# Turning the silu products on the matrix engine instead of by DMA, and attention scores as pairs of 64-row products, in a one-core attention and mixture-of-experts block

## The chip, the cores and the metric

One Trainium2 chip; the program runs on one core. The metric is the device time of one execution in microseconds (us). Engines: PE (TensorE; PEld are its weight loads), DVE (VectorE), ACT (ScalarE), POOL (GpSimd), SP (SyncE, which here only issues DMAs). A wait is on a semaphore that another instruction raises; each engine works through its own list in order.

## The reference

```python
x = x + xattn(layernorm(x), ctx, ctx, wq, wk, wv, wo, mask)  # x: 2 x 1024 x 256, ctx: 2 x 64 x 256
#   16 heads of 16; att = q k^T / sqrt(16), masked to -inf, softmax over 64 keys, times v, times wo^T
x = x + ffn(layernorm(x), w_router, w_gate, w_up, w_down)    # 8 experts, inner width 704
#   probs = softmax(z w_router^T); the two best experts of each token, weights divided by their sum
#   out = sum over its experts of weight * (silu(z w_gate^T) * (z w_up^T)) w_down^T
```

## The kernel before

**Attention.** The 2048 tokens are 16 tiles of 128, in G = 4 groups of GT = 4 tiles. The engines run a pipeline written out by hand: each has a loop over g (PE lines 1296 to 1325, ACT 705 to 733, DVE 917 to 939) whose body names the stages of groups g-3 to g+3 in a fixed order; of_group skips those that don't exist. In iteration g PE makes scores, turn_p (transposes of the shifted scores) and, for the group before, sum_heads, heads, spread and project. scores(g, j, c) (L1187, L1189) makes the scores of tile j for the 8 heads of half c in one PSUM bank: a float32 product with 128 rows of q against k_block, which is zero but for the 16 rows of each head, and a bfloat16 product that adds the mask. shift (L845, L849, DVE) takes the maximum of each head and subtracts it, turn_p (L1199) turns the result, exps (L650, ACT) makes the exponentials. The two banks of ps_s are released one by one: scores(g, j+1, 0) waits only for the shift of its own bank. add_x (L878) adds the attention's output to x and makes the statistics of the second norm; POOL makes the inverse root of these in some 16 small dependent steps (roots), ACT scales the rows (norm_z, L608), PE turns them (turn_z_rows, L1276) in the next iteration, and router and turn_logits follow. POOL's list has roots_x for groups 1 to 3 ahead of the first roots_z. Between these, ACT squares the expert weights (squares, L682) and makes the high float16 half of each (highs, L697), and DVE makes the low half (lows, L894).

**Routing.** Each token's two choices get slots in TILES = 39 tiles of 128 rows, each of one expert.

**Experts.** For tile t, POOL gathers the rows (L548), PE turns them (turn_z, L1357), ACT and DVE split them in two float16 halves (z_high L763, z_low L943). gate_up (L1372) makes 4 chunks of 352 columns in PSUM banks 0 to 3, 6 products each: chunks 0 and 1 are the gate, 2 and 3 the up part. ACT applies silu (L771), DVE multiplies (hidden, L1065) into hid, 128x704 float32. ACT copies hid to float16 rows (L781), DVE makes the low half (rows_low, L1080, L1081), and SP issues one DMA transpose (L420) of both halves into z_s or head_work, by turns. down (L1387 to L1391) multiplies the turned halves with the expert's w_down: 5 column blocks x 3 products, and two for the last block, of which the last, L1391, takes 64 rows. weigh (L1074) scales the result, POOL adds it to out with an indirect DMA (add_rows, L557), each after the one before has landed.

PE's order is gate_up(t), turn_z(t+1), down(t-2). The expert number is loaded into a register (expert_of, L1395) ahead of each gate_up and each down. In the first 8 tiles ACT and DVE also split w_down of one expert a tile (down_high L758, down_low L1086), and 2 halves of the last expert's gate weights. The token weights come from 32 small products (L1409) after gate_up(1); DVE copies them (L1107), and PE first waits for that (w_ready) ahead of down(0), after gate_up(2).

Of the kernel before, what the change touches and what calls it, by code (L numbers as in the profile page):

```python
# [57 lines left out]
LOOPS = (TILES - 3) // 2  # L58
ZS = 3
# [5 lines left out]
EARLY = E  # L65
# [7 lines left out]
def block_kernel(nc, x, ctx_t, mask, wq, wk, wv, wo, w_router, w_gu, w_dn, out):  # L73
    ctx = ExitStack()
    with ctx:
# [53 lines left out]
        def cut(words, region=None):  # L129
# [30 lines left out]
        hid = cut(I, region_b)  # L160
        h_rows = cut(2 * I, region_b).bitcast(F16).rearrange("p (s n) -> p s n", s=2)
# [31 lines left out]
        HP = 2 * IC - 1  # L193
        y_out = xn[:, 0:2]
        ht = [v.bitcast(F16).rearrange("p (c n) -> p c n", c=HP)
              for v in (z_s[:].rearrange("p a n -> p (a n)")[:, 0:I],
                        head_work[:, 0:I])]
# [49 lines left out]
        pg = psum[:, 0:4]  # L247
        ps_y = psum[:, 6]
# [18 lines left out]
        waited = sem("waited")  # L267
# [60 lines left out]
        hhi_ready = sem("hhi_ready")  # L328
        hlo_ready = sem("hlo_ready")
        h_turned = [sem(f"h_turned{i}") for i in range(2)]  # L330
# [61 lines left out]
        def _(sp):  # L392
# [31 lines left out]
        def _(pool):  # L424
# [155 lines left out]
            for t in range(ZS):  # L580
                gather(t)
# [3 lines left out]
            for t in range(ZS, ZS + 3):  # L585
                gather(t)
            pool.wait_ge(idx_ready, 2)
            for t in range(TILES):
                if t + ZS + 3 < TILES:
                    gather(t + ZS + 3)  # L590
                add_rows(t)
# [5 lines left out]
        def _(act):  # L597
# [38 lines left out]
            @of_group  # L636
            def move_q(g):
                act.wait_ge(q_prod, g + 1)
                if g >= 2:
                    act.wait_ge(s_prod, (g - 1) * GT)  # L640
# [4 lines left out]
            def exps(g, j, c):  # L645
                n = g * GT + j
                act.wait_ge(pt_prod, 2 * n + c + 1)
                if g:
                    act.wait_ge(o_prod, g * KC)
                act.activation(pt[:, 4 * c:4 * c + 4, j * P:(j + 1) * P],  # L650
                               ps_p[:, c].rearrange("p (a n) -> p a n", a=4), ACT.Exp).then_inc(pt_ready, 1)
# [53 lines left out]
            for g in range(-2, G + 2):  # L705
                exps(g - 1, 3, 0)
                exps(g - 1, 3, 1)
                move_z(g - 2)
                highs(g - 2, 0, 0)
                move_lt(g - 2)  # L710
                if g < G:
                    squares(g - 1, 1, 0)
                move_o(g - 1, 0)
                exps(g, 0, 0)
                move_o(g - 1, 1)
                highs(g - 2, 0, 1)
                move_x(g + 1)
                exps(g, 0, 1)
                if g < G:
                    squares(g - 1, 1, 1)  # L720
                    shorten(g - 1)
                highs(g - 2, 1, 0)
                exps(g, 1, 0)
                exps(g, 1, 1)
                if g < G - 1:
                    squares(g, 0, 0)
                    squares(g, 0, 1)
                highs(g - 2, 1, 1)
                move_q(g + 1)
                exps(g, 2, 0)  # L730
                norm_x(g + 2)
                exps(g, 2, 1)
                norm_z(g - 1)
# [32 lines left out]
            def act_tile(t, s, turn, last=False, prepare=None):  # L766
                for c in range(2):
                    act.wait_ge(gu_prod, 4 * t + c + 1)
                    act.wait_ge(hid_ready, 2 * t + FIRST)
                    act.sem_inc(waited, 1)  # L770
                    act.activation(gate[:, c * CW:(c + 1) * CW], pg[:, c, 0:CW], ACT.Silu,  # L771
                                   scale=inv_tile[:, bass.ds(t, 1)]).then_inc(gate_ready, 1)
                if not last:
                    act.wait_ge(gu_prod, 4 * t + 4)
                    z_high(t + 1)
                if prepare is not None:
                    down_high(prepare)
                act.wait_ge(hid_ready, 2 * t + 2 + FIRST)
                if turn is not None:
                    act.wait_ge(h_turned[s], 16 * turn)  # L780
                act.activation(h_rows[:, s, 0:I], hid, ACT.Copy).then_inc(hhi_ready, 1)  # L781
# [4 lines left out]
            for t in range(EARLY + 1):  # L786
                act_tile(t, t % 2, t // 2 if t > 1 else None, prepare=t if t < EARLY else None)
                if 0 < t <= KC:
                    high(E - 1, t - 1)
            with act.Fori(EARLY // 2, LOOPS) as r:  # L790
                act_tile(2 * r + 1, 1, r)
                act_tile(2 * r + 2, 0, r + 1)
            act_tile(TILES - 2, 1, LOOPS)
            act_tile(TILES - 1, 0, LOOPS + 1, last=True)


        @block.vector
        def _(dve):
# [40 lines left out]
            def shift(g, j, c):  # L839

                n = g * GT + j
                of_half = slice(HC * c, HC * (c + 1))
                dve.wait_ge(s_prod, 2 * n + c + 1)
                ps3 = ps_s[:, c].rearrange("p (h k) -> p h k", h=HC)
                dve.tensor_reduce(mx[:, j % 2, of_half], ps3, AX.X, ALU.max).then_inc(mx_ready, 1)  # L845
                dve.wait_ge(mx_ready, 2 * n + c + 1)
                if n >= 2:
                    dve.wait_ge(pt_prod, 2 * (n - 2) + c + 1)
                dve.tensor_tensor(s_buf[:, j % 2].rearrange("p (h k) -> p h k", h=H)[:, of_half], ps3,  # L849
                                  mx[:, j % 2, of_half].unsqueeze(2).broadcast_to([P, HC, S2]),  # L850
# [66 lines left out]
            for g in range(-2, G + 2):  # L917
                shift(g, 0, 0)
                lows(g - 3, 1, 0)
                shift(g, 0, 1)  # L920
                lows(g - 3, 1, 1)
                invert(g - 1)
                move_logits(g - 2)
                divide(g - 1, 0)
                shift(g, 1, 0)
                divide(g - 1, 1)
                lows(g - 2, 0, 0)
                shift(g, 1, 1)
                lows(g - 2, 0, 1)
                add_x(g - 1)  # L930
                stats_x(g + 3)
                shift(g, 2, 0)
                if g == G:
                    last_norm()
                if g < G:
                    move_norms(g - 1)
                shift(g, 2, 1)
                shift(g, 3, 0)
                shift(g, 3, 1)

# [119 lines left out]
            def hidden(t):  # L1060
                for c in range(2):
                    dve.wait_ge(gu_prod, 4 * t + 3 + c)
                    dve.wait_ge(gate_ready, 2 * t + c + 1 + FIRST)
                    dve.wait_ge(hlo_ready, t)
                    dve.scalar_tensor_tensor(hid[:, c * CW:(c + 1) * CW], pg[:, 2 + c, 0:CW],  # L1065
                                             uinv_tile[:, bass.ds(t, 1)], gate[:, c * CW:(c + 1) * CW],
                                             ALU.mult, ALU.mult).then_inc(hid_ready, 1)

            def weigh(t, s, turn):

                dve.wait_ge(y_prod, t + 1)
                if turn is not None:
                    dve.wait_ge(added[s], 16 * turn)
                dve.tensor_scalar(y_out[:, s], ps_y[:, 0:D], w_slot[:, bass.ds(t, 1)], None, ALU.mult)\  # L1074
                    .then_inc(y_ready, 1)

            def rows_low(t, s):
                at_last = (IC - 1) * P
                dve.wait_ge(hhi_ready, t + 1)
                dve.tensor_tensor(h_rows[:, s, I:I + IL], hid[:, at_last:], h_rows[:, s, at_last:I], ALU.subtract)  # L1080
                dve.tensor_tensor(h_rows[:, s, I + IL:], hid[:, 0:at_last], h_rows[:, s, 0:at_last],  # L1081
# [381 lines left out]
```

## Time and profile before

| | us |
|---|---|
| median of 3 runs (lowest, highest) | 433.26 (431.89, 434.73) |
| the profiled execution, whole | 431.43 |
| its span in the profile | 429.7 |
| granted TensorE clock, mean of the span | 0.939 of full speed |

The profile shows one execution, start and length of every instruction from the start of the span. "Idle before" is how long an engine had nothing to do ahead of an instruction, with the instruction that released it. Matmuls are pipelined: one product lasts longer than the distance to the next, so rates are read from start to start.

### The profile page before, as it was taken

To read this page: it belongs to the slowest core of one execution; us is meant where nothing else is said; L and a number is where in the kernel's file an instruction comes from. 1 tells how busy PE (TensorE), PEld (TensorE's weight loads), DVE (VectorE), ACT (ScalarE), POOL (GpSimd) and SP (SyncE) were. 2 spreads that over 40 slices of the span, in tenths; PEclk is the share of its full clock that TensorE was granted. 3 is DMA by queue.
4 is the path that set the end of the run, shared out by engine and by line. 5 is a ranking of instruction groups with operands and counts; after the bars stand their busy time and mean duration, and the time that the engine had idled before them with its cause. 6 is when DMAs were issued, how large, how long until landed. Compare 5 with 4: busy or idle time off the path is not lost.

```text
span 429.7 us, 8915 instructions
## 1 busy us (share of the span) xinstructions
PE 361.6 (84%) x2575; PEld 239.3 (56%) x2575; DVE 259.2 (60%) x522; ACT 210.3 (49%) x335; POOL 153.1 (36%) x249
## 2 busy tenths in 40 slices
PE   3799999999784312889999999999999999999960
PEld 2354566645543211467666766777667776677740
DVE  4777565887978778689766444544445444454410
ACT  1267568786664598475563434343343433334300
POOL 7332030040230045924444444344444444442221
PEclk9899999999999555899999999999999999999986
DMA  8996011020111690165458777575555665565620
GB/s 286 424 424 256 2 50 50 0 93 8 49 51 49 244 390 15 38 104 93 86 93 111 117 107 106 83 105 106 104 101 101 104 112 105 99 97 91 93 38 0
DMA packets 73333, 49.29 MB, mean 115 GB/s; under 512 B 58992, under 2 KB 69488, under 8 KB 72272
## 3 DMA queue, kind: packets, MB, share of 16 engines
q1 hardware_dynamic: 65376, 38.80, 34.0%
q0 software_dynamic: 7488, 9.32, 14.2%
q10 hardware_dynamic: 432, 0.66, 0.5%
q8 instruction: 26, 0.43, 0.4%
q14 instruction: 11, 0.09, 0.1%
HBM read 26.31 MB, written 9.31 MB: 83 GB/s over the span
## 4 chain that ended last, share of the span: by engine, by line
PE 72%; DVE 14%; issue 5%; ACT 4%; DMA 2%; POOL 0%; ACTq 0%; DVEq 0%; SPq 0%; POOLq 0%
PE psum L1372 33%; PE psum L1187 5%; PE psum L1387 5%; PE psum L1389 5%; PE psum L1388 5%; PE psum L1172 4%; DVE gu L894 3%; PE psum L1199 3%; PE psum L1228 2%; PE psum L1357 2%; PE psum L1391 2%; PE psum L1241 2%; PE psum L1253 2%; PE psum L1189 1%; DMA z_s<-region_b 1%
## 5 line engine op out<-in xcount | busy, mean ns | idle before, releaser
L1372 PE MATMUL psum<-gu,region_b 128*128 x936 | 148.1, 315 | 7.0 <-DVE region_b L943 2.6
L1372 PEld LDWEIGHTS psum<-gu,region_b 128*128 128x128 f16 x936 | 90.0, 98 | 58.0 <-issue 12.5
L557 POOL DMA_INDIRECT out<-xn,s_idx x39 | 63.0, 1616 | 95.8 <-DVE xn L1074 69.8
L1065 DVE SCALAR_TENSOR_TENSOR region_b<-psum,uinv_tile,region_b 128x352 f32<-128x352 f32 x78 | 44.8, 582 | 77.5 <-PE psum L1372 77.4
L771 ACT ACTIVATE region_b<-psum,inv_tile 128x352 f32<-128x352 f32 x78 | 43.0, 553 | 73.8 <-PE psum L1372 73.8
L548 POOL DMA_INDIRECT region_b<-z_rows,g_idx x39 | 43.0, 1104 | 49.6 <-PE psum L1357 41.9
L763 ACT ACTIVATE region_b<-psum 128x256 f16<-128x256 f32 x39 | 14.9, 383 | 52.0 <-PE psum L1357 52.0
L781 ACT ACTIVATE region_b<-region_b 128x704 f16<-128x704 f32 x39 | 30.7, 788 | 9.9 <-DVE region_b L1065 9.8
L1187 PE MATMUL psum<-region_a 128*128 128x512 f32 x64 | 33.4, 604 | 1.4 <-ACT region_a L642 0.7
L1081 DVE TENSOR_TENSOR region_b<-region_b 128x640 f16<-128x640 f32 x39 | 31.9, 819 | 0.0
L1387 PE MATMUL psum<-region_a,z_s 128*128 x100 | 28.0, 280 | 3.6 <-DMA z_s<-region_b 2.6
L377 POOL TENSOR_SCALAR newton<-mv 128x4 f32<-128x4 f32 x6 | 1.4, 229 | 76.5 <-DVE mv L809 64.3
L1388 PE MATMUL psum<-region_a,z_s 128*128 x100 | 28.0, 280 | 0.0
L1389 PE MATMUL psum<-region_a,z_s 128*128 x100 | 28.0, 280 | 0.0
L697 ACT ACTIVATE gu<-gu,wscale 128x1408 f16<-128x1408 f32 x16 | 23.2, 1463 | 8.3 <-DVE gu L894 8.3
L845 DVE TENSOR_REDUCE mx<-psum 128x8 f32<-128x512 f32 x32 | 21.9, 684 | 8.5 <-PE psum L1189 7.7
L1387 PE MATMUL psum<-region_a,head_work 128*128 x95 | 25.9, 273 | 1.1 <-DVE xn L1074 1.1
L894 DVE SCALAR_TENSOR_TENSOR gu<-gu,wscale 128x1408 f16<-128x1408 f32 x16 | 26.5, 1678 | 0.0
L650 ACT ACTIVATE region_a<-psum 128x512 f32<-128x512 f32 x32 | 18.5, 595 | 15.9 <-PE psum L1199 11.3
L1080 DVE TENSOR_TENSOR region_b<-region_b 128x64 f16<-128x64 f32 x39 | 8.8, 225 | 28.4 <-ACT region_b L781 28.4
L1389 PE MATMUL psum<-region_a,head_work 128*128 x95 | 25.9, 273 | 0.0
L1388 PE MATMUL psum<-region_a,head_work 128*128 x95 | 25.9, 273 | 0.0
(212 smaller groups left out, 574.8 us busy)
## 6 DMA issues: line engine op xcount, KB each, us to landing
gu<-in_w_gu SPq DMA_DIRECT2D x8, 1408.0 KB, 20.2
region_a<-in_w_dn SPq DMA_DIRECT2D x8, 768.0 KB, 9.8
region_b<-in_x SPq DMA_DIRECT2D x4, 512.0 KB, 6.5
out<-region_b SPq DMA_DIRECT2D x4, 512.0 KB, 3.2
z_rows<-z_s SPq DMA_DIRECT2D x4, 512.0 KB, 3.0
region_b<-z_rows,g_idx POOLq DMA_INDIRECT x39, 2.9
out<-xn,s_idx POOLq DMA_INDIRECT x39, 3.9
z_s<-region_b SPq DMA_TRANSPOSE x20, 3.6
```

The source lines that it names most:

```text
L548: pool.indirect_dma_start(out=z_in[:, t % ZS], out_offset=None, in_=z_rows, in_offset=bass.IndirectOffsetOnAxis(ap=g_idx[:, t:t + 1], axis=0),
L557: pool.indirect_dma_start(out=out, out_offset=bass.IndirectOffsetOnAxis(ap=s_idx[:, t:t + 1], axis=0), in_=y_out[:, t % 2], in_offset=None ...
L771: act.activation(gate[:, c * CW:(c + 1) * CW], pg[:, c, 0:CW], ACT.Silu, scale=inv_tile[:, bass.ds(t, 1)]).then_inc(gate_ready, 1)
L781: act.activation(h_rows[:, s, 0:I], hid, ACT.Copy).then_inc(hhi_ready, 1)
L894: dve.scalar_tensor_tensor(gu_k(gu_part(e, 1), half), gu_k(gu_raw(e), half), wscale[:, e:e + 1], gu_k(gu_part(e, 0), half), ALU.mult, ALU. ...
L1065: dve.scalar_tensor_tensor(hid[:, c * CW:(c + 1) * CW], pg[:, 2 + c, 0:CW], uinv_tile[:, bass.ds(t, 1)], gate[:, c * CW:(c + 1) * CW], ALU ...
L1081: dve.tensor_tensor(h_rows[:, s, I + IL:], hid[:, 0:at_last], h_rows[:, s, 0:at_last], ALU.subtract).then_inc(hlo_ready, 1)
L1187: pe.matmul(ps_s[:, c], qt2[:, g % 2, c, j * P:(j + 1) * P], k_block[:, g // GB, c].rearrange("p h k -> p (h k)"), start=True, stop=False)
L1372: last = pe.matmul(pg[:, c, 0:CW], z[:, k], gu[:, bass.ds(e, 1), part, k, c * CW:(c + 1) * CW] .rearrange("p o n -> p (o n)"), start=(k == ...
L1387: pe.matmul(ps_y[:, 0:D], ht_hi[:, c], rows(0, c), start=(c == 0), stop=False)
L1388: pe.matmul(ps_y[:, 0:D], ht_lo[:, c], rows(0, c), start=False, stop=False)
L1389: pe.matmul(ps_y[:, 0:D], ht_hi[:, c], rows(1, c), start=False, stop=False)
```

## The change

It has three parts. (1) hid goes through PE: after down(t-1), turn_h(t) turns the six 128-column blocks of hid, float32, into two PSUM banks; ACT copies 128x768 of them as the high half, DVE subtracts for the low half. hid is padded to 768 columns by a third small product on DVE. down runs one tile behind instead of two, always with 128 rows. The last two loops of ACT and DVE are unrolled, the DMA transposes are gone, and the ring of gathered rows has 5 places instead of 3. PE waits for w_ready and the low half of w_down ahead of gate_up(2), since down(0) and turn_h(1) now stand there. turn_h(0) stands in the middle of gate_up(1). The expert's number is loaded once a tile, in the middle of the gate_up before. (2) scores(g, j) makes all 16 heads: per half c two products of 64 rows and 256 columns, into different banks, and then two mask products. It waits for both shifts of the tile before. (3) The three lists of the groups have a new order: turn_z_rows of group g-1 moves into iteration g, ahead of turn_p(g, 3), and norm_z ahead of exps(g, 2); statistics of x come one iteration later; all four lows and squares of a group stand in one iteration.

```diff
-ZS = 3
+ZS = 5
...
-            for t in range(TILES):
-                if t > 1:
-                    sp.wait_ge(y_prod, t - 1)
-                sp.wait_ge(hlo_ready, t + 1)
-                sp.dma_start_transpose(ht[t % 2], h_rows[:, t % 2]).then_inc(h_turned[t % 2], 16)
...
             for g in range(-2, G + 2):                                        # ACT
+                highs(g - 2, 0, 1); move_o(g - 1, 0); squares(g - 1, 0, 0); move_o(g - 1, 1)
+                move_x(g + 1); exps(g, 0, 0); squares(g - 1, 0, 1); highs(g - 2, 1, 0); exps(g, 0, 1)
+                squares(g - 1, 1, 0); highs(g - 2, 1, 1); squares(g - 1, 1, 1); exps(g, 1, 0)
+                shorten(g - 1); exps(g, 1, 1); move_q(g + 1); norm_z(g - 1)
+                exps(g, 2, 0); exps(g, 2, 1); move_z(g - 1); exps(g, 3, 0); exps(g, 3, 1)
+                move_lt(g - 1); highs(g - 1, 0, 0); norm_x(g + 2)
...
-                act.wait_ge(hid_ready, 2 * t + 2 + FIRST)
-                act.activation(h_rows[:, s, 0:I], hid, ACT.Copy).then_inc(hhi_ready, 1)
+                act.wait_ge(th_prod, t + 1)
+                act.activation(ht_hi, ps_h[:, 0:IC * P].rearrange("p (c n) -> p c n", c=IC),
+                               ACT.Copy).then_inc(hth_ready, 1)
...
             for g in range(-2, G + 2):                                        # DVE
+                shift(g, 0, 0); shift(g, 0, 1); invert(g - 1); move_logits(g - 2); shift(g, 1, 0)
+                divide(g - 1, 0); lows(g - 2, 0, 0); divide(g - 1, 1); lows(g - 2, 0, 1); shift(g, 1, 1)
+                stats_x(g + 2); add_x(g - 1); shift(g, 2, 0); shift(g, 2, 1); lows(g - 2, 1, 0)
+                shift(g, 3, 0); move_norms(g - 1); shift(g, 3, 1); lows(g - 2, 1, 1)
...
-                    dve.wait_ge(hlo_ready, t)
+                    dve.wait_ge(th_prod, t)
+                    if c == 1:
+                        last = dve.scalar_tensor_tensor(hid[:, I:I + P - IL], pg[:, 3, CW - IL:CW], ...)
...
+            def turned_low(t):
+                dve.wait_ge(hth_ready, t + 1)
+                dve.tensor_tensor(ht_lo..., ps_h[:, 0:at_last], ht_hi[:, 0:IC - 1]..., ALU.subtract)
+                dve.tensor_tensor(ht_hi[IL:, IC - 1], ps_h[IL:, at_last:at_last + P], ht_hi[IL:, IC - 1],
+                                  ALU.subtract).then_inc(htl_ready, 1)
...
+            hidden(0); z_low(1); turned_low(0); down_low(0); hidden(1); z_low(2); down_low(1)
+            # slot_map and w_slot as before, then:
+            weigh(0); turned_low(1)
+            for t in range(2, TILES):
+                hidden(t); z_low(t + 1); down_low(t) if t < E; weigh(t - 1); turned_low(t)
+                low(E - 1, t - 2) if t < 2 + KC
...
             def scores(g, j):
                 if n:
+                    pe.wait_ge(s_shifted, 2 * n)
+                for c in range(KC):
+                    for u in range(2):
+                        rows = slice(u * P // 2, (u + 1) * P // 2)
+                        pe.matmul(ps_s[:, u, c * 4 * S2:(c + 1) * 4 * S2],
+                                  qt2[rows, g % 2, c, j * P:(j + 1) * P],
+                                  k_block[rows, g // GB, c, 4 * u:4 * u + 4]..., start=(c == 0), stop=False)
+                for u in range(2):
+                    pe.matmul(ps_s[:, u]..., ident16[:], keys, start=False, stop=True).then_inc(s_prod, 1)
...
             for g in range(-1, G + 2):                                        # PE
+                scores(g, 0); router(g - 2); sum_heads(g - 1); heads(g - 1, 0); turn_logits(g - 2)
+                turn_x(g + 1); scores(g, 1); spread(g - 1, 0); heads(g - 1, 1); spread(g - 1, 1)
+                turn_p(g, 0, 0); turn_p(g, 0, 1); project(g - 1); turn_p(g, 1, 0); scores(g, 2)
+                turn_p(g, 1, 1); queries(g + 1); scores(g, 3); turn_p(g, 2, 0); norms(g - 1)
+                turn_p(g, 2, 1); turn_z_rows(g - 1); turn_p(g, 3, 0); turn_p(g, 3, 1)
...
+            def turn_h(t):
+                pe.wait_ge(hid_ready, 2 * t + 2 + FIRST)
+                pe.wait_ge(hth_ready, t)
+                pe.wait_ge(htl_ready, t)
+                for c in range(IC):
+                    last = pe.transpose(ps_h[:, c * P:(c + 1) * P], hid[:, c * P:(c + 1) * P], ident[:])
+                last.then_inc(th_prod, 1)
...
+            turn_z(0); gate_up(0); turn_z(1)
+            pe.wait_ge(dsum_moved, 1)
+            gate_up(1, turned=0); turn_z(2)
+            # the 32 products of the token weights, then:
+            pe.wait_ge(w_ready, 1)
+            pe.wait_ge(dlo_done, 1)
+            down(0); turn_h(1)
             for t in range(2, TILES):
+                gate_up(t); turn_z(t + 1)
+                if t <= E:
+                    pe.wait_ge(dlo_done, t)
+                down(t - 1); turn_h(t)
+            down(TILES - 1)
```

(The ordered lists stand here as one call after another; conditions on the first and last groups are left out.)

## Rows read from the trace of the kernel before

**Rows 1.** The page's first part: busy time, share and instructions
```profile
PE 361.6 (84%) x2575; PEld 239.3 (56%) x2575; DVE 259.2 (60%) x522; ACT 210.3 (49%) x335; POOL 153.1 (36%) x249
```

**Rows 2.** Chain that ended last: starts of gate_up of tiles 8 and 38
```profile
223.82 3.75 PE psum L1372 x24
...
403.43 3.77 PE psum L1372 x24
```

**Rows 3.** Timeline of one steady expert tile: start, length, engine, line
```profile
283.63 3.75 PE L1372 MATMUL psum<-gu,region_b 128*128 x24
...
287.22 0.38 PE L1357 MATMUL psum<-ident,region_b 128*128 128x128 f32 x2
...
287.43 0.27 PE L1387 MATMUL psum<-region_a,z_s 128*128 x1
...
289.07 0.27 PE L1390 MATMUL psum<-region_a,z_s 128*128 x1
...
289.28 0.28 PE L1391 MATMUL psum<-region_a,z_s 64*128 x1
...
289.78 3.75 PE L1372 MATMUL psum<-gu,region_b 128*128 x24 [0.22 <-issue]
```

**Rows 4.** Source line 1395, the sequencer's loads of expert numbers: min/median/max ns
```profile
L1395 PEldq TENSOR_LOAD <-e_reg x78: 296/308/1062, 170.9 to 411.9; - x78
```

**Rows 5.** Groups by line and shape: busy us, mean ns, idle before
```profile
L1065 DVE SCALAR_TENSOR_TENSOR region_b<-psum,uinv_tile,region_b 128x352 f32<-128x352 f32 x78 | 44.8, 582 | 77.5 <-PE psum L1372 77.4
...
L1081 DVE TENSOR_TENSOR region_b<-region_b 128x640 f16<-128x640 f32 x39 | 31.9, 819 | 0.0
...
L894 DVE SCALAR_TENSOR_TENSOR gu<-gu,wscale 128x1408 f16<-128x1408 f32 x16 | 26.5, 1678 | 0.0
...
L849 DVE TENSOR_TENSOR region_a<-psum,mx 128x512 f32<-128x512 f32 x32 | 22.1, 692 | 1.1
...
L650 ACT ACTIVATE region_a<-psum 128x512 f32<-128x512 f32 x32 | 18.5, 595 | 15.9 <-PE psum L1199 11.3 <-PE psum L1228 4.5
```

**Rows 6.** Timeline of the first expert tiles
```profile
178.75 1.57 ACT L758 ACTIVATE region_a<-region_a,dscale 128x1536 f16<-128x1536 f32 x1
...
181.90 1.81 DVE L1086 SCALAR_TENSOR_TENSOR region_a<-region_a,dscale 128x1536 f16<-128x1536 f32 x1
...
183.89 0.74 PE L1409 MATMUL psum<-region_b,o_raw 128*128 128x80 f16 x16
...
185.32 3.75 PE L1372 MATMUL psum<-gu,region_b 128*128 x24 [0.70 <-DVE region_b L943]
...
188.75 0.23 DVE L1107 COPY slot_map<-psum 128x80 f32<-128x80 f32 x1
```

**Rows 7.** Timeline of the end
```profile
415.02 0.39 PE L1387 MATMUL psum<-region_a,z_s 128*128 x1 [2.62 <-DMA z_s<-region_b]
...
415.94 1.55 POOL L557 DMA_INDIRECT out<-xn,s_idx  x1 [3.59 <-DMA out<-xn,s_idx]
...
418.84 0.48 DVE L1074 TENSOR_SCALAR xn<-psum,w_slot 128x256 f32<-128x256 f32 x1 [5.92 <-PE psum L1391]
...
420.11 1.55 POOL L557 DMA_INDIRECT out<-xn,s_idx  x1 [2.61 <-DVE xn L1074]
```

**Rows 8.** Timeline of the attention: PE in iteration 2, DVE and ACT in iteration 3
```profile
66.40 1.02 PE L1187 MATMUL psum<-region_a 128*128 128x512 f32 x2
67.26 0.38 PE L1189 MATMUL psum<-bias,ident 128*128 128x512 bf16 x1
...
73.41 1.06 PE L1228 MATMUL psum<-region_a 128*32 128x512 f32 x8
...
114.30 0.38 DVE L809 BATCH_NORM_AGGREGATE mv<-st 128x2 f32<-128x6 f32 x4
...
119.34 2.08 ACT L608 ACTIVATE z_s<-region_b,newton 128x256 f32<-128x256 f32 x4 [0.49 <-POOL newton L386]
```

**Rows 9.** Windows of two iterations of the attention: length, busy us of each engine
```profile
42.80:70.00 27.20, 27.11 (x185) 15.95 (x187) 17.13 (x33) 16.46 (x31) 5.19 (x26) 1.00 0.11 37
...
97.80:122.50 24.70, 21.06 (x176) 12.74 (x176) 21.26 (x36) 17.18 (x26) 5.91 (x23) 1.00 0.07 24
```

More of the change, by code:

```diff
@@ L64 @@
 HID_DOWN = 2.0 ** -6
-EARLY = E
 FIRST = 1
@@ L578, in down_scales @@
                 pool.tensor_scalar(dinv[:], dinv[:], 1.0 / HALF_RANGE, None, ALU.mult).then_inc(dscale_ready, 1)
-            for t in range(ZS):
+            for t in range(3):
                 gather(t)
@@ L584, in _ @@
             weights_in_tiles(1, wlo)
-            for t in range(ZS, ZS + 3):
+            for t in range(3, ZS):
                 gather(t)
@@ L785, in _ @@
             act.wait_ge(route, INV_STEP)
-            for t in range(EARLY + 1):
-                act_tile(t, t % 2, t // 2 if t > 1 else None, prepare=t if t < EARLY else None)
+            for t in range(TILES):
+                act_tile(t)
                 if 0 < t <= KC:
                     high(E - 1, t - 1)
[L790 to L794, printed above, removed]
         @block.vector
@@ L1071, in weigh @@
+                    if c == 1:
+                        last = dve.scalar_tensor_tensor(hid[:, I:I + P - IL], pg[:, 3, CW - IL:CW],
+                                                        uinv_tile[:, t:t + 1], gate[:, I - IL:I],
+                                                        ALU.mult, ALU.mult)
+                    last.then_inc(hid_ready, 1)
+            def weigh(t):
                 dve.wait_ge(y_prod, t + 1)
-                if turn is not None:
-                    dve.wait_ge(added[s], 16 * turn)
@@ L1090, in _ @@
             z_low(1)
-            rows_low(0, 0)
+            turned_low(0)
             down_low(0)
-            def dve_tile(t, s, turn, last=False, prepare=None, first=False):
-                hidden(t)
-                if not last:
-                    z_low(t + 1)
-                rows_low(t, s)
-                if prepare is not None:
-                    down_low(prepare)
-                if not first:
-                    weigh(t - 2, s, turn)
-            dve_tile(1, 1, None, first=True, prepare=1)
+            hidden(1)
+            z_low(2)
+            down_low(1)
             dve.wait_ge(w_map_prod, 1)
@@ L1118, in _ @@
             dve.wait_ge(w_ready, 3)
-            for t in range(2, EARLY + 1):
-                dve_tile(t, t % 2, (t - 2) // 2 if t > 3 else None, prepare=t if t < EARLY else None)
+            weigh(0)
+            turned_low(1)
+            for t in range(2, TILES):
+                hidden(t)
+                if t + 1 < TILES:
+                    z_low(t + 1)
+                if t < E:
+                    down_low(t)
+                weigh(t - 1)
+                turned_low(t)
                 if t < 2 + KC:
                     low(E - 1, t - 2)
-            with dve.Fori(EARLY // 2, LOOPS) as r:
-                dve_tile(2 * r + 1, 1, r - 1)
-                dve_tile(2 * r + 2, 0, r)
-            dve_tile(TILES - 2, 1, LOOPS - 1)
-            dve_tile(TILES - 1, 0, LOOPS, last=True)
-            weigh(TILES - 2, 1, (TILES - 2) // 2)
-            weigh(TILES - 1, 0, (TILES - 1) // 2)
+            weigh(TILES - 1)
         @block.tensor
@@ L1411, in _ @@
             last.then_inc(w_map_prod, 1)
+            pe.wait_ge(w_ready, 1)
+            pe.wait_ge(dlo_done, 1)
+            down(0, e_of[0])
+            turn_h(1)
             for t in range(2, TILES):
```

243 lines of the change are left out of this document (117 added, 126 removed).

## The prediction, made before the changed kernel ran

> **What bounds the kernel now.** I read the page first, then the chain that ended last, windows by stage, timelines of each stage, and groups by line. The page shows PE busy 361.6 us of 429.7, DVE 259.2, ACT 210.3 [rows 1]. From 223.82 to 403.43 the chain is nothing but PE: thirty gate_ups, 5.987 us apart [rows 2]. Within such a tile PE gives 3.59 us to gate_up (283.63 to 287.22), 0.21 to two transposes (to 287.43), 0.109 to each product of down (fifteen distances, 287.43 to 289.07), so 17 x 0.109 = 1.86. That is 5.66; the other 0.32 is empty: 0.10 ahead of the 64-row product L1391, and after it 0.39 in this tile and 0.11 in its neighbours [rows 3]. So the experts' part costs what PE issues, and whatever is added to PE there is paid in full.
>
> The attention (to 147 us) is in its first full iteration bound by PE, 27.11 busy of 27.2, DVE 17.13, ACT 16.46; in a later one, with the weights' low halves on DVE, by nobody fully: PE 21.06, DVE 21.26 of 24.7, in chains between the two [rows 9].
>
> **Steady expert tiles.** The change adds six float32 transposes. Two take 0.21 now, so six take 0.64 [rows 3]. PE is in order and full, and nothing can hide them. It removes the 64-row product and one of the two register loads a tile. Such a load holds the sequencer 0.3 us, at times 1.06 [rows 4]; before gate_up it comes when PE has only the last products of down left, in the new place in mid gate_up, where the array is slower than the sequencer (0.15 us a product against 0.109). So I expect the 0.32 of gaps to vanish almost whole: 5.66 + 0.64 = 6.30, taken as 6.32. Bounds: 6.30 with no gap, 6.62 with all of it. Thirty tiles: +10.0 us (from +9.4 to +19).
>
> Do the other engines keep up? turn_h(t) wants hid: the second L1065 ends about 1 us after gate_up, the small new product takes it to 1.3, and PE is at down(t-1) until 2.1 after gate_up. ACT then copies 768 columns from PSUM: 512 take 0.595, so some 0.8; DVE's low half was 0.82 and stays near that, plus a small piece [rows 5]. Both are ready about 2.2 us after the next gate_up starts, and down wants them at 3.8. The cover is 1.6 us; without it each us of lateness would cost a us a tile. The DMA transposes go; they were hidden in these tiles, so that gives nothing.
>
> **First expert tiles.** Here a wait moves. Before, gate_up(2) started at 185.32, and DVE copied the token weights only at 188.75, which held down(0), behind gate_up(2) [rows 6]. Now down(0) stands ahead of gate_up(2). I follow the chain with old lengths. gate_up(1) starts at 179.7; turn_h(0), in its middle, ends at 182.2; ACT's copy is done at 183.1, the low half on DVE at 184.2. ACT's silu of tile 1 stood behind that copy and ends at 184.2, the up part at 184.0. DVE: low half of w_down(0) 1.81, to 186.0; the products of tile 1, 2 x 0.58 + 0.2, to 187.3; z_low, to 187.7; low half of w_down(1), 1.81, to 189.5 (its high half, 1.57 on ACT, is ready at 186.3); the copy L1107, to 189.8 [rows 5, 6]. Only then down(0) (1.9) and turn_h(1) (0.64), and gate_up(2) at 192.4: 7.1 us later than before. All this time PE has work only until 184.6 (end of L1409, [rows 6]): 5.2 us empty.
>
> Then tiles 2 to 7: two of them carry a low half of the last expert's weights on DVE, 1.68 [rows 5], behind the low half of w_down and the turned low half, so the product of the next tile comes about 0.5 us late for turn_h. I count 6.3 + 6.95 + 6.8 + 3 x 6.32 = 39.0 where 38.5 stood (185.32 to 223.82): +0.5. After the empty 5 us PE may run at half speed for a while: after a wait of 2.62 us the products of the last down stood 0.21 apart, and from 415.02 to 418.84 down took twice its 1.9 [rows 7]. That would be up to 1.9 here; I take half, +0.9. Head: +8.5 (bounds +3, if DVE's small work fits in better or the copy runs earlier, and +11).
>
> The Trainium skill, "TensorE: Matmul & The Clock Gate", Part 1, states that the array's clock falls from 2.4 to 1.2 GHz when it has been idle and comes back after activity; the 0.21 us rows agree with the lower level. By that rule the head costs the whole 1.9, and the sum would be 1 us more.
>
> **The end.** Before, gate_up(38) at 403.43 and the last weigh at 418.84, 15.4 later: down(37), the transposed DMA, down(38) at half speed. Now: gate_up 3.6, down(37) 1.86, turn_h 0.64 and its latency, to 6.3; ACT 0.8; DVE 1.1; down(38) from 8.3 to 10.4 at full clock, 12.2 at half. But each scatter waits for the landing of the one before: it came 5.14 us after the start of that one (415.94, its idle 3.59, its own 1.55) [rows 7]. weigh(37) at 5.6 puts its scatter at 6.9, so the last one can't start before 12.0 (13.5 with the slow down(38)), where 16.7 stood. Gain 4.7 or 3.2; I take 4.0. Nothing else of the end changes (9.6 us from the last scatter).
>
> **Attention, the products.** A half's score product takes 0.86 (66.40 to 67.26, in two passes) and its mask product 0.21, so a tile takes 2.13. Pairs of 64-row products are not in this trace. The nearest row is L1228: four 32-column products of 512 columns, eight passes, take 1.0 us, where one such product alone takes 0.86; so parts of the array do work side by side [rows 8]. Paired, a tile's four score products of 256 columns take 0.86 in place of 1.71; unpaired 1.71, no gain. I take paired: 1.28 a tile, 3.4 a group, PE's sum for an iteration falls from 26.8 to 23.4. The cost of going between 128-row and 64-row products, by the gaps around L1391, is 0.1 to 0.2 each way [rows 3], up to 1.2 a group.
>
> The Trainium skill, "TensorEngine Tiling (Array Packing)", Key Properties, says that a change of tiling mode drains the array; the gaps at L1391 agree. It speaks against one switch a tile, and is in the 1.2.
>
> **Attention, the order.** PE's saving is spent only if nothing else becomes late. Three things do. (a) scores(j+1) now waits for both shifts (4 x 0.69 of DVE a tile, [rows 5]): DVE stands still for the 1.3 us of scores unless it has other work; in iteration 0 it mostly hasn't. (b) turn_z_rows(g-1) stands ahead of turn_p(g, 3) in the same iteration. It needs norm_z, and that needs POOL's roots: 4.7 us from the end of the statistics (114.68) to norm_z (119.34), and 2.1 for norm_z [rows 8]. With add_x and its statistics done about 18 to 19 us into the iteration, turn_z_rows starts at 25 to 26, and two turn_p and the exponentials come behind it: the iteration can't be under 26 to 28. In iteration 1 POOL first has the roots of x(3), whose statistics come one iteration later now. (c) all four lows of a group (6.7 us of DVE) fall in iteration 2, where two stood. By hand, from sum_heads to sum_heads: iteration 0 gains 1.7, iteration 1 goes from 27.2 to 28, iteration 2 from 27.8 to 27.4, iteration 3 from 24.7 to 25.9, the tail gains 0.7 since move_lt no longer stands behind a high. Sum: -0.8, taken as -1. Bounds: -9 (PE's whole saving comes through) and +7 (unpaired, or every chain a little worse).
>
> **Sum.** -1.0 + 8.5 + 10.0 - 4.0 = +13.5 us. The profiled execution took 431.43, 0.4% under the median 433.26 of the runs, which scatter by 2.8; I add to 432.5, between them: 446.0, 3.1% slower. About 1% is what a measurement of this kernel can tell from no change.
>
> **Rivals.**
> A (0.70): the above, 441 to 451.
> B (0.12): the attention's new order works: the chain through norm_z is shorter than I think, and PE's 3.4 a group over four groups, less switches, gives 8 to 10. For it: PE was 100% busy in the first iterations [rows 9]. Against: DVE and ACT are as near their limits once highs and lows run. Then 432.5 - 9 + 14.5 = 438, or 435 with a head of 6.
> C (0.08): the other side, faster. It needs the DMA transposes to have been dearer than seen, in the first tiles: down(0) had waited for a transpose and the weights together. The mechanism is the wait ahead of gate_up(2): if DVE's list let the token weights through by 185.5, the head would cost nothing but the down moved up (1.9, returned at the end), and with B's attention -9, end -5, steady +9.4 the sum is -3; with 2 us more from a first iteration without a stall, -5, thus 427 to 430. It decides below a head of +2. Against it: 1.81 + 1.36 + 1.81 of DVE stand ahead of the copy in the code.
> D (0.10): worse than A. The 64-row products don't run side by side, or their switches drain more: +2.5 an iteration on chains (b), +7 in all, and gaps of 0.3 stay in each tile: 455 to 462.
>
> The range 437 to 454 takes in A, most of B, and half of the bounds of steady and attention. Faster by over 1% (below 428.9): 0.06; within 1%: 0.12; slower: 0.82.
>
> **What would show it.** gate_up to gate_up 6.3 us in the steady part, and no gap after down; gate_up(2) some 7 us later after its predecessor, with PE empty before it and L1107 as its releaser; the last weigh 10 to 12 us after gate_up(38); in the attention, pairs of 64-row products starting together, sum_heads still 26 to 28 apart, with PE waiting at turn_z_rows for L608. Wrong would be: a tile period under 6.2 (transposes cheaper than 0.107), sum_heads 24 apart, or gate_up(2) within 3 us of its old place.

## The result and the profile after

The changed kernel takes 447.93 us (median of 4 runs, 446.35 to 452.24) against 433.36 of the kernel before (median of 4): a ratio of 1.035 (95% interval 1.027 to 1.044), slower. The prediction was 446.0, range 437 to 454. The profiled execution is the longest of the four, 452.24 with a span of 450.5, and before's, 431.43, lies under all four of its timed runs, so lengths of stages are compared rather than ends. Ratios here and below leave out executions in a slower state of the chip, of which there were two, both among run 1's ten. In the tables and text below, line numbers of the changed kernel differ: gate_up L1374, turn_z L1343, turn_h L1354, down L1390 to L1394, weigh L1063, score products L1173, mask products L1178, turn_z_rows L1266, sum_heads L1204, the copy of the token weights L1088.

The page of the changed kernel, its first part, beside [rows 1]:

```profile
PE 374.5 (83%) x2873; PEld 271.8 (60%) x2873; DVE 275.3 (61%) x561; ACT 211.5 (47%) x335; POOL 155.9 (35%) x249
```

The chain that ended last, with the starts of gate_up 2, 8 and 38, beside [rows 2]:

```profile
201.62 3.58 PE psum L1374 x24
...
240.03 3.58 PE psum L1374 x24
...
429.30 3.58 PE psum L1374 x24
```

(The chain puts these starts 0.16 later than the timeline, which has 201.46, 239.87 and 429.14; lengths below are from the timeline.) Tiles 8 to 38 now take 189.27 us, 6.309 a tile, where 179.61 stood: +9.7. The timeline of one tile of the changed kernel, beside [rows 3]:

```profile
284.03 3.74 PE L1374 MATMUL psum<-gu,region_b 128*128 x24
...
287.61 0.38 PE L1343 MATMUL psum<-ident,region_b 128*128 128x128 f32 x2
...
289.57 0.27 PE L1394 MATMUL psum<-region_a,region_b 128*128 x1
289.68 0.82 PE L1354 MATMUL psum<-ident,region_b 128*128 128x128 f32 x6
...
290.34 3.74 PE L1374 MATMUL psum<-gu,region_b 128*128 x24
```

Everything follows without a gap: 3.58, 0.21, 17 products to 289.68, and the six transposes 0.66. Windows of the changed kernel (length, busy us of PE, PEld, DVE, ACT, POOL, granted clock), by iterations of the attention and then by parts of the experts' stage, beside [rows 9]:

```profile
41.80:70.10 28.30, 25.49 (x218) 16.32 (x221) 18.82 (x42) 17.20 (x32) 7.93 (x39) 1.00 0.11 39
70.10:100.30 30.20, 27.50 (x226) 17.72 (x218) 23.05 (x39) 23.69 (x38) 7.65 (x23) 0.94 0.10 35
100.30:128.10 27.80, 22.95 (x200) 15.92 (x192) 22.45 (x38) 19.68 (x30) 7.48 (x23) 0.84 0.12 39
...
178.50:201.50 23.00, 17.17 (x114) 11.70 (x115) 12.70 (x27) 6.61 (x9) 9.29 (x11) 0.73 0.09 24
201.50:240.00 38.50, 38.37 (x297) 29.43 (x295) 31.07 (x49) 24.86 (x32) 15.92 (x12) 1.00 0.23 35
240.00:429.30 189.30, 189.30 (x1473) 147.38 (x1471) 100.70 (x212) 69.00 (x120) 75.99 (x57) 1.00 0.25 40
```

The first two tiles have 23 us for 17.2 of PE work, at a clock of 0.73, where 12.5 us stood before gate_up(2) (172.8 to 185.3, [rows 6] for the end). After that PE is full. The timeline there shows what held it:

```profile
191.18 1.82 DVE L1076 SCALAR_TENSOR_TENSOR region_a<-region_a,dscale 128x1536 f16<-128x1536 f32 x1
...
193.03 1.08 DVE L1050 SCALAR_TENSOR_TENSOR region_b<-psum,uinv_tile,region_b 128x352 f32<-128x352 f32 x2
...
194.70 1.82 DVE L1076 SCALAR_TENSOR_TENSOR region_a<-region_a,dscale 128x1536 f16<-128x1536 f32 x1
...
196.44 0.23 DVE L1088 COPY slot_map<-psum 128x80 f32<-128x80 f32 x1
...
196.81 0.39 PE L1390 MATMUL psum<-region_a,region_b 128*128 x1 [4.52 <-DVE slot_map L1088]
...
197.00 0.42 PE L1391 MATMUL psum<-region_a,region_b 128*128 x1
...
200.41 1.21 PE L1354 MATMUL psum<-ident,region_b 128*128 128x128 f32 x6
```

DVE does the low half of w_down(0), the products of tile 1, the low half of w_down(1), and only then the copy that down(0) waits for; down(0) runs from 196.8 to 200.4, its products 0.21 us apart, and turn_h(1) takes 1.05 instead of 0.66: the granted clock of this stretch is 0.53, so nearly all of it runs at 1.2 GHz, the lower of the clock's two levels. The end, beside [rows 7]:

```profile
436.04 1.55 POOL L547 DMA_INDIRECT out<-xn,s_idx  x1 [4.54 <-DVE xn L1063]
...
437.61 0.28 PE L1390 MATMUL psum<-region_a,region_b 128*128 x1 [2.21 <-DVE region_b L1071]
437.72 0.27 PE L1391 MATMUL psum<-region_a,region_b 128*128 x1
...
439.67 0.48 DVE L1063 TENSOR_SCALAR xn<-psum,w_slot 128x256 f32<-128x256 f32 x1 [2.27 <-PE psum L1394]
440.93 1.55 POOL L547 DMA_INDIRECT out<-xn,s_idx  x1 [3.34 <-DVE xn L1063]
```

The last weigh is 10.5 us after gate_up(38), not 15.4, with down(38) at full clock; from the start of gate_up(38) to the end of the span 21.4 us stand where 26.3 stood.

In the attention the pairs show as eight passes in 1.07 us, beside [rows 8], and the wait of turn_z_rows:

```profile
25.56 1.13 PE L1173 MATMUL psum<-region_a 64*128 64x256 f32 x8
26.63 0.60 PE L1178 MATMUL psum<-bias,ident 128*128 128x512 bf16 x2
...
66.11 1.09 PE L1266 MATMUL psum<-ident,z_s 128*128 128x128 f32 x8 [2.04 <-ACT z_s L598]
...
70.07 1.93 PE L1204 MATMUL psum<-region_a,head_work 128*32 128x128 f32 x64
...
94.69 1.34 PE L1266 MATMUL psum<-ident,z_s 128*128 128x128 f32 x8 [2.43 <-ACT z_s L598]
95.82 1.92 PE L1189 MATMUL psum<-ident,region_a 128*128 128x128 f32 x8
97.66 1.68 PE L1173 MATMUL psum<-region_a 64*128 64x256 f32 x8
```

A tile's scores take 1.51 us from start to start (25.56 to 27.07, where turn_p begins), not 2.13. But PE stands for 2.0 us at turn_z_rows in iteration 1 and for 2.4 in iteration 2. After the first of these the work runs at full clock, and sum_heads (L1204) follows 3.96 us later; after the second much of it runs at half clock (eight transposes 1.92 instead of 1.04, scores 1.68 instead of 1.13), and sum_heads, at 100.27, follows 5.58 us later. With the longer iterations gate_up(0) starts at 178.51 in this profile, 5.7 us later than in before's.

### The profile page after: what moved, and what is told of

Its sections match the earlier page's. It is cut to its first block, busy times and chain, and to the rows that moved or that the text cites. A ratio compares the mean times of both kernels' runs of the same rounds, so it can differ in the third digit from the quotient of the medians.

```text
span 450.5 us, 8924 instructions
## 1 busy us (share of the span) xinstructions
PE 374.5 (83%) x2873; PEld 271.8 (60%) x2873; DVE 275.3 (61%) x561; ACT 211.5 (47%) x335; POOL 155.9 (35%) x249
## 4 chain that ended last, share of the span: by engine, by line
PE 56%; DVE 6%; issue 3%; ACT 2%; DMA 1%; POOL 0%; ACTq 0%; POOLq 0%; DVEq 0%
PE psum L1374 30%; PE psum L1354 6%; PE psum L1390 5%; PE psum L1391 5%; PE psum L1392 5%; PE psum L1343 2%; ACT region_b L672 1%; DVE o_raw L1009 1%; PE psum L1394 1%; PE psum L1393 1%; PE psum L1243 1%; DVE region_a L1076 1%; DMA region_b<-z_rows,g_idx 1%; DVE xn L1009 1%; PE psum L1266 0%
## 5 line engine op out<-in xcount | busy, mean ns | idle before, releaser
L1374 PE MATMUL psum<-gu,region_b 128*128 x936 | 148.9, 316 | 2.5 <-DVE region_b L928 2.5
L1374 PEld LDWEIGHTS psum<-gu,region_b 128*128 128x128 f16 x936 | 92.4, 99 | 49.3 <-issue 3.1
L770 ACT ACTIVATE region_b<-psum 128x768 f16<-128x768 f32 x39 | 31.6, 810 | 78.7 <-PE psum L1354 78.7
L1390 PE MATMUL psum<-region_a,region_b 128*128 x195 | 53.9, 276 | 6.7 <-DVE slot_map L1088 4.5
L1069 DVE TENSOR_TENSOR region_b<-psum,region_b 128x640 f16<-128x640 f32 x39 | 32.1, 823 | 36.5 <-ACT region_b L770 36.5
L1392 PE MATMUL psum<-region_a,region_b 128*128 x195 | 53.9, 276 | 0.0
L1391 PE MATMUL psum<-region_a,region_b 128*128 x195 | 53.9, 276 | 0.0
L1063 DVE TENSOR_SCALAR xn<-psum,w_slot 128x256 f32<-128x256 f32 x39 | 18.8, 483 | 34.5 <-PE psum L1394 34.5
L1354 PE MATMUL psum<-ident,region_b 128*128 128x128 f32 x234 | 32.4, 275 | 0.1
L1354 PEld LDWEIGHTS psum<-ident,region_b 128*128 128x128 f32 x234 | 27.2, 143 | 1.2 <-DVE region_b L1054 0.7
L1390 PEld LDWEIGHTS psum<-region_a,region_b 128*128 128x128 f16 x195 | 19.3, 99 | 9.1 <-issue 7.1
L834 DVE TENSOR_TENSOR region_a<-psum,mx 128x512 f32<-128x512 f32 x32 | 22.1, 691 | 1.1
L1173 PE MATMUL psum<-region_a 64*128 64x256 f32 x128 | 18.7, 412 | 4.7 <-DVE region_a L834 3.5
```

Of the source, the lines that this page charges most:

```text
L770: act.activation(ht_hi, ps_h[:, 0:IC * P].rearrange("p (c n) -> p c n", c=IC), ACT.Copy).then_inc(hth_ready, 1)
L1069: dve.tensor_tensor(ht_lo.rearrange("p c n -> p (c n)"), ps_h[:, 0:at_last], ht_hi[:, 0:IC - 1].rearrange("p c n -> p (c n)"), ALU.subtract)
L1354: last = pe.transpose(ps_h[:, c * P:(c + 1) * P], hid[:, c * P:(c + 1) * P], ident[:])
L1374: last = pe.matmul(pg[:, c, 0:CW], z[:, k], gu[:, bass.ds(e, 1), part, k, c * CW:(c + 1) * CW] .rearrange("p o n -> p (o n)"), start=(k == ...
L1390: pe.matmul(ps_y[:, 0:D], ht_hi[:, c], rows(0, c), start=(c == 0), stop=False)
L1391: pe.matmul(ps_y[:, 0:D], ht_lo[:, c], rows(0, c), start=False, stop=False)
```

## The experiments

Ratios are to the kernel before, timed on the same chip beside the runs; it took 433.86 us beside runs 1 to 4, 432.79 beside runs 5 to 8 and 432.04 beside runs 9 to 12.

**1. attn_new.** The hunks of exps, shift, scores, turn_p and the three orders alone, with before's experts.

> The kernel before with the attention of the changed kernel alone (64-row score products, new order), experts as before. Theory (from the two traces, from which the first expert tile starts 5.7 us later): the new order makes turn_z_rows wait for norm_z, and the waits let the clock fall; sum_heads stands 28, 30 and 28 us apart where 27.3, 27.7 and 24.7 stood: +4 to +6 us, 437 to 440. Rival (my prediction on record): the attention ends within 1 us of before, 431 to 434, and the +5.7 of the one profiled execution is scatter of the clock.

Measured 434.04 us (ten runs, 428.4 to 438.0), ratio 0.998 (0.994 to 1.002). In its one profile sum_heads stands 28.3, 30.2 and 26.6 us apart, and from the first sum_heads to the last router transpose it is 108.6 us against 104.0. The theory falls by the time, though its profile fits it; of the ten executions one took 428.4 and one 438.0, so a single one says little. My prediction of -1 stands here, but the interval (-2.6 to +0.7 us) doesn't tell it from no change.

**2. ffn_new.** All other hunks, with before's attention.

> The kernel before with the expert part of the changed kernel alone, attention as before. Theory: first tiles +8.5 to +10.5, steady tiles +9.7, end -4 to -5: +13 to +16, 446 to 449. Rival: the head is shorter when the array is warm at its start, +9 to +11, 443.

446.11 us (445.3 to 447.1), ratio 1.027 (1.024 to 1.031): +12. That is just under the +13 to +16 expected. In its profile tiles 0 to 8 take 60.0 us (before 51.0), 8 to 38 189.3, the end 21.4. So the experts' part is most of the loss. Down(0) again follows the copy, here its row:

```profile
191.82 0.34 PE L1385 MATMUL psum<-region_a,region_b 128*128 x1 [4.52 <-DVE slot_map L1086]
```

**3. rows128.**

```diff
-                pe.matmul(ps_y[:, 0:D], ht_hi[0:IL, IC - 1], rows(1, IC - 1, IL), start=False, stop=True)
+                pe.matmul(ps_y[:, 0:D], ht[s][:, IC - 1], rows(1, IC - 1), start=False, stop=True)
```

> The kernel before with one edit: the last product of down takes 128 rows (of both operands) in place of 64, so that no product of the expert part has another shape; the sum gains the product of the two low halves of the last 64 columns. Theory: the gaps of 0.10 before and 0.11 after the 64-row product are the price of going between 128 and 64 rows; they go, 0.2 us a tile, 39 tiles: -7 to -8 us, 425.5, tiles 5.8 us apart. Rival: the gaps belong to the register loads of the expert's number; then nothing or up to 2 us is gained and the gap of 0.3 stays.

432.89 us, ratio 0.999 (0.996 to 1.002). The theory falls: the gap ahead of L1391 is gone, but the one after it has grown by as much:

```profile
292.40 0.27 PE L1391 MATMUL psum<-region_a,z_s 128*128 x1
292.94 3.82 PE L1372 MATMUL psum<-gu,region_b 128*128 x24 [0.26 <-issue]
```

Something else sets the tile's 5.98 us, and "issue" says that the profile shows nothing that PE waited for.

**4. pairs_old_order.** Scores, exps and shift of the change, ACT's and DVE's order of before, on PE turn_p(g-1, 3, 0); scores(g, 0); turn_p(g-1, 3, 1); turn_z_rows(g-2); sum_heads(g-1); router(g-2); turn_p(g, 0, *); ... scores(g, 2) and scores(g, 3) around queries.

> The kernel before with the 64-row score products in pairs, but the old order of the groups on ACT and DVE and nearly the old one on PE (turn_z_rows and turn_p of tile 3 one iteration later, as before; scores made whole); experts as before. Theory: with turn_z_rows off the path, PE's 0.62 us a tile come through in the first iterations: sum_heads 25.5 to 26.5 us apart in iteration 1 and 2, -3 to -5 us in all, 428 to 430. Rival: the pairing gives nothing in any order, since scores now wait for both shifts: within 1.5 us of 433.

442.01 us, ratio 1.018 (1.015 to 1.022): worse than both foresaw. In the profile sum_heads is 27.5, 28.9 and 31.9 us apart. The pairs need an order made for scores that come whole; which place of this one costs most wasn't taken apart.

**5. rows128_oneload.** The edit of run 3, and the expert's number loaded once a tile, in the middle of the gate_up before.

```diff
+                    if c == 2 and t + 1 < TILES:
+                        e_next = expert_of(t + 1)
...
-                down(t - 2, t % 2, (t - 2) // 2, expert_of(t - 2))
+                down(t - 2, t % 2, (t - 2) // 2, e_of[t - 2])
```

> The kernel before, last product of down with 128 rows, and the expert's number loaded once a tile, in the middle of the gate_up before, and kept for down; DMA transposes, order and attention as before. The run with the 128 rows alone kept tiles 5.98 us apart: the gap ahead of L1391 went, the one after it grew. Theory now: PE's sequencer is the one that is late, by its two register loads a tile; with one load, in gate_up, the tile falls to the products alone, 5.66 to 5.70 us: 36 tiles x 0.3 = -10 to -11 us, 423. Rival: the sequencer needs the 0.3 for its address arithmetic whatever the loads; then tiles stay above 5.9 and the time within 2 us of 433.

420.93 us, ratio 0.974 (0.970 to 0.978): faster than the kernel before by 12 us and than the changed one by 27. The tiles are 5.654 us apart, PE without a gap. The edit both drops one load and moves the other to mid gate_up; no run tells these two apart.

```profile
303.39 0.27 PE L1397 MATMUL psum<-region_a,head_work 128*128 x1
303.50 3.74 PE L1377 MATMUL psum<-gu,region_b 128*128 x24
```

**6. w_bank.** On the changed kernel; DVE's copy moves ahead of down_low(1) as well.

```diff
             z_low(2)
-            down_low(1)
...
+            down_low(1)
...
+            pe.wait_ge(htl_ready, 1)
-                last = pe.matmul(ps_y[:, 0:2 * TC], ...
+                last = pe.matmul(ps_h[:, IC * P:IC * P + 2 * TC], ...
-            pe.wait_ge(w_ready, 1)
             pe.wait_ge(dlo_done, 1)
             down(0, e_of[0])
+            pe.wait_ge(w_ready, 1)
             turn_h(1)
```

> The changed kernel with the token weights out of the way: their 32 products go to a free part of the turned tile's bank, PE waits for their copy only after down(0), ahead of turn_h(1), and DVE makes the copy and the slot weights ahead of the low half of w_down(1). Theory: gate_up(2) was held by DVE's list ahead of the copy (9 us empty or at half clock); down(0) then starts about when the low half of w_down(0) is ready or when the low half of w_down(1) was, 3 to 4 us earlier than in the changed kernel; the array stays at full clock, -3 to -6 us, 442 to 445. Rival: it is dlo_done or ACT's list that holds it as well: within 1.5 us of 448.

447.26 us (444.3 to 449.8), ratio 1.034 (1.027 to 1.040): in time within the scatter of the changed kernel, in the profile tiles 0 to 8 take 54.9 us instead of 61.4. The time doesn't tell the two apart, so the edit was made again on a steadier base (run 11). The four executions go in pairs by mean granted clock: 444.3 and 445.1 us at 0.937, 449.4 and 449.8 at 0.917. The attention is the changed kernel's, and its profile shows in iteration 2 the same wait, but full clock after it:

```profile
95.96 1.09 PE L1266 MATMUL psum<-ident,z_s 128*128 128x128 f32 x8 [2.43 <-ACT z_s L598]
...
97.86 1.13 PE L1173 MATMUL psum<-region_a 64*128 64x256 f32 x8
```

So this iteration takes 28.6 us (clock 1.00) where the changed kernel's profile has 30.2 (0.94). Iteration 1 is the other way round, 29.9 (0.94) against 28.3 (1.00), after the same wait of 2.04.

**7. unpaired.** In the changed kernel rows = slice(0, P): the same four products, on 128 rows.

> The changed kernel with the score products on all 128 rows (both operands; the added rows of k_block are zero), four of 256 columns a tile as before, so that nothing runs side by side: what the pairs alone are worth in the new order. Theory: 0.62 us a tile on PE, of which the waits at turn_z_rows and for both shifts hide part; +5 to +9 us, 453 to 457. Rival: the waits hide all of it (as PE is idle there): within 2 us of 448.

453.07 us (452.7 to 453.7), ratio 1.046 (1.044 to 1.049): 5.1 over the changed kernel. From the start of the four score products to the mask products it is 1.79 us instead of 1.07 (25.56 to 26.63 in the changed kernel), here at the same place:

```profile
25.58 1.95 PE L1173 MATMUL psum<-region_a 128*128 128x256 f32 x8
27.37 0.59 PE L1178 MATMUL psum<-bias,ident 128*128 128x512 bf16 x2
```

The products do run in pairs, and in this order the pairs are worth 5 us. With ffn_new (446.1, old attention) that makes the new order with whole scores cost 7 us, which the pairs give back but for 2.

**8. z_later.** In the changed kernel PE gets scores(g, 0); turn_z_rows(g-2); router(g-2); sum_heads(g-1); ACT gets move_z(g-2); highs(g-2, 0, 0); move_lt(g-2) first and norm_z(g-1) after exps(g, 3, 1).

> The changed kernel with norm_z, turn_z_rows, move_z and move_lt at their old places, one iteration later: the rest of the new order and the pairs stay. Theory: the wait of turn_z_rows for norm_z (2.0 to 2.4 us in each of three iterations, and the half clock after it) is what eats the pairs' gain; without it sum_heads stands 26 to 27 us apart, -4 to -6 us, 442 to 444. Rival: the new limit is the round trip between scores and shifts, and DVE; then within 2 us of 448.

457.37 us, ratio 1.057 (1.053 to 1.062). The theory falls in this form: the wait is now at the start of the next iteration, and router, behind turn_z_rows and ACT's copy, stands ahead of sum_heads:

```profile
100.87 1.09 PE L1266 MATMUL psum<-ident,z_s 128*128 128x128 f32 x8 [1.04 <-ACT z_s L598]
103.14 0.65 PE L1277 MATMUL psum<-zt,wr_s 128*32 128x128 f32 x16 [1.17 <-ACT zt L656]
103.60 1.93 PE L1204 MATMUL psum<-region_a,head_work 128*32 128x128 f32 x64
```

**9. oneload64.** Run 5 with the last product on 64 rows again.

> The kernel before with one load of the expert's number a tile, in mid gate_up, kept for down; the last product of down keeps its 64 rows. Both edits together took the tile from 5.98 to 5.65 us, the 128 rows alone gave nothing. Theory: the 64-row product costs its two gaps of 0.1 once the sequencer is no longer late: tiles 5.85 us, -4 to -6 us, 427 to 429. Rival: the loads alone made the whole gap, tiles 5.66, 421.

428.15 us, ratio 0.989 (0.984 to 0.994); tiles 5.863 us apart. So the edit of the loads is worth 0.12 us a tile by itself, and the 64-row product 0.21, but only together with that edit.

**10. six_transposes.** Run 5 with, after each down in the loop, six times

```diff
+                    pe.transpose(psum[:, 4 + c // 4, (c % 4) * P:(c % 4 + 1) * P], iota_f[:], ident[:])
```

> The kernel before with 128 rows and one load, and six float32 transposes of a constant tile after each down from tile 2 on, into two free banks, which nobody reads: the price of turn_h on PE alone, with the DMA transposes still doing the work. Theory: nothing hides them and they cost 0.65 us a tile, 37 times: tiles 6.31 us, as in the changed kernel, +24 us on 421, 445. Rival: part of turn_h's price in the changed kernel is its waits (hid, the copies); then tiles here are under 6.2.

441.89 us, ratio 1.021 (1.016 to 1.026); tiles 6.309 us apart, to the third digit those of the changed kernel. The DMA transposes still run here, and the period is that of a kernel without them: in a steady tile they cost nothing. The six transposes on PE cost what they cost there, with no waits in it:

```profile
289.71 0.27 PE L1397 MATMUL psum<-region_a,head_work 128*128 x1
289.82 0.82 PE L1427 MATMUL psum<-ident,iota_f 128*128 128x128 f32 x6
290.48 3.74 PE L1377 MATMUL psum<-gu,region_b 128*128 x24
```

The time is 3 us under the 445 expected. Tiles 2, 3 and 4 take 6.5 to 7.0 us in run 5 already, and there the transposes add nothing; over tiles 2 to 7 they add 1.4 us, not 3.9. What paces those tiles wasn't taken apart.

**11. ffn_w_bank.** The edit of run 6 on ffn_new.

> The changed expert part with the old attention (446.1 us, little scatter), and the token weights out of the way as in the run on the changed kernel: their products in a free part of the turned tile's bank, DVE's copy ahead of the low half of w_down(1), PE waiting for it ahead of turn_h(1). Theory: gate_up(2) comes 4 to 6 us earlier: -4 to -6 us, 440 to 442. Rival: in time, unlike in one profile, nothing: 445 to 447.

442.76 us (441.8 to 443.9), ratio 1.023 (1.019 to 1.027), against 446.11: 3.4 less, just short of the 4 to 6 expected. Between gate_up(1) and gate_up(2) 9.1 us stand instead of 14.5, and down(0) runs at full clock. The wait on the token weights, with the half clock after it, was the cause of about 3 to 5 us of the head. The 3.3 us left over before's 5.8 are mostly down(0) and two turn_h, which now stand there.

**12. faster_new_attention.** Run 5 with the changed kernel's attention.

> The kernel before with 128 rows and one load, and the changed kernel's attention (pairs and new order). Theory: the attention is worth what it was on the kernel before, -1 us, within 2: 419 to 422, with more scatter. Rival: +3, as its one profile had it: 424.

425.74 us (423.6 to 426.1), ratio 0.983 (0.979 to 0.988): 4.8 over run 5, and over the rival's 424 too. Here the new attention loses, as its profiles say. Run 5 stays the fastest kernel.

## Why the prediction was right, point by point

**Steady tiles**: 6.32 us and +10.0 were said, 6.309 and +9.7 measured. Both terms hold by themselves: the transposes 0.655 (run 10 less run 5), the gaps of 0.32 gone (5.98 to 5.654, run 5). Behind the second stood two causes, named together in the prediction, and they aren't additive: run 3 took one away for nothing, run 9 the other for 0.12, run 5 both for 0.33. That fits a sequencer that is late with its loads and a cost of the odd shape hidden in its lateness; no run shows the sequencer's lateness itself.

**First tiles**: +8.5 said; 61.4 against 51.0 in the changed kernel's profile (+10.3), 60.0 in ffn_new's (+9.0). down(0) was to start 10.1 us after gate_up(1) (179.7 to 189.8), behind DVE's list; it started 10.3 after. The order of the instructions on DVE came as written, and run 11 shows the wait to be the cause. The step that was mis-sized is the clock: "I take half, +0.9". down(0) ran wholly at 0.21 us a product in both profiles, so the 1.9 that stood beside it by the rule of the Trainium skill's page "TensorE: Matmul & The Clock Gate", Part 1, was the better term. With it the head is +9.4. turn_h(1), too, ran at half clock in the changed kernel (1.05 for 0.66), not in ffn_new. The +0.5 for tiles 2 to 7 didn't come: 38.4 us for 38.5. gate_up(0) itself varied, 5.35 us in before's profile and 6.50 in the changed kernel's, by where the clock rose.

**The end**: -4.0 said, -4.9 between the two profiles. Before's old end varies, 24.5 to 26.3 us in the eight profiles that have it, while the new one took 21.4 in four of six (the others 21.9 and 23.0), so the gain is mostly 3.2 to 4.9. The last down stayed at full clock after 2.2 us of waiting; the scatter's landing didn't bind, since the one before was done when weigh came.

**Attention**: -1 said. -0.9 (plus or minus 1.6) with before's experts (run 1), about +2 on the changed experts (447.9 against 446.1), +4.8 on run 5. The profiles, too, say a loss: with before's attention gate_up(0) starts at 172.8 to 176.0 us in seven of them, with the changed one at 176.2 to 178.5 in four. The pieces: pairing saves 0.62 us a tile, not 0.85, since the four products take 1.07 and not 0.86; the difference of 0.21 is what a visit to another shape costs in run 9 too. This agrees with the drain that the Trainium skill's page "TensorEngine Tiling (Array Packing)", Key Properties, states for a change of tiling mode. Iteration 1 was to be 28 and is 28.3. Iterations 2 and 3 were to be 27.4 and 25.9; in the profile they are 30.2 and 27.8. The step that failed there: turn_z_rows does wait for norm_z as said, but after such a wait PE's work can run at 1.2 GHz for a while (granted clock 0.94 and 0.84 in these windows), and then the next iteration begins 1.6 us late. I had priced the clock only for the experts. It is a matter of the single execution: with the same code and the same waits the changed kernel's profile fell to half clock in iteration 2 and w_bank's in iteration 1 (run 6). The old attention has this as well, but only in iteration 3, which took 24.7 us at clock 1.00 in four profiles and 26.0 to 26.2 at 0.93 in three. The clock isn't the whole miss: at 1.00 iteration 2 still took 28.6, not 27.4, and which chain that is wasn't taken apart. Why run 1 shows nothing of the loss in time where run 12 does stays open. Executions with the new attention differ by 9.6 us in ten (run 1), 5.9 in four (the changed kernel) and 5.4 in four (run 6), but only 2.5 in run 12; the kernel before differs by 4.7 in nineteen.

**Sum**: +13.5 said, +14.6 between the medians. That these lie so near each other is in part luck: in time the experts' part cost 12.3 us (run 2) where +14.5 was said, and the attention about 2 where -1 was said, and the two errors cancel. Of the rivals, B (the order gains 8 to 10) and C (head free) are out; of D, one half (no pairing) is out by run 7 and the other (gaps of 0.3 that stay) by the 6.309. "Nothing can hide them" was right of the steady tiles (not of the first ones, run 10), but the sum hides that before's own 0.32 a tile could be had without the change.

## What to carry to other kernels

When one engine is full and in order, price an edit by what it adds there, however idle the engine that it relieves: here DMA transposes beside a full TensorE cost nothing, and six transposes on it cost 0.65 us a tile. A gap of a few tenths labelled "issue" in each round of a loop can be the sequencer's own work; count its register loads, try them where the products are long, and take two suspected causes away together before dropping either. A wait that is moved ahead of a product must be read against the whole list of the engine that ends it. And a wait of 2 us on PE can cost most of its length again, by the half clock after it, in one execution and not in the next, so one profile doesn't price it.

## What wasn't expected of the hardware

Two loads of a register a tile, 0.3 us each by their rows [rows 4], and one product of another shape cost 0.33 us of 5.98 together, and removing the odd shape alone gave 0.0. A 64-row product between 128-row ones costs 0.21 us, half before and half after (run 9: 0.20 and 0.21 from start to start around it, against 0.11 between products of one shape). And the same wait of 2.0 or 2.4 us in the same code was followed by half clock in one execution and by full clock in another (run 6), which moves an iteration by 1.6 us.
